# The second routing table made after step 4, first table read whole, projections by four, last projection by halves

**Profile.** How to read it: one execution, slowest core, us unless ns; L and a number is a source line. 1 busy time by engine, 2 the same in 40 slices (tenths; PEclk the granted TensorE clock), 3 DMA queues, 4 the chain that set the end, 5 groups by cost and what they waited for, 6 DMA issues and landing times.

```text
span 82.1 us, 1289 instructions; the slowest of 8 cores (80.3 to 82.1 us)
## 1 busy us (share of the span) xinstructions
PE 69.3 (85%) x378; PEld 33.2 (40%) x378; DVE 45.1 (55%) x176; ACT 31.9 (39%) x80; POOL 32.8 (40%) x58
## 2 busy tenths in 40 slices
PE   0019999978499999999499999999988999999950
PEld 0004666867376333363134244243323244344240
DVE  4688644532986979359705708537254318357320
ACT  6006432334031335654527426246261237037030
POOL 6156000202140260042899263059999996000000
PEclk9999999999999999999999999999999999999999
DMA  0510399760000000169611597999900000010002
GB/s 25 102 27 14 92 213 179 144 154 12 0 0 0 0 0 16 73 143 243 185 24 64 192 32 160 271 239 229 217 12 0 0 0 8 0 57 7 0 0 64
DMA packets 8359, 6.56 MB, mean 80 GB/s; under 512 B 3488, under 2 KB 6304, under 8 KB 8352
## 3 DMA queue, kind: packets, MB, share of 16 engines
q1 hardware_dynamic: 8192, 6.41, 36.2%
q10 hardware_dynamic: 160, 0.07, 0.3%
HBM read 6.14 MB, written 0.33 MB: 79 GB/s over the span
## 4 chain that ended last, share of the span: by engine, by line
PE 72%; POOL 8%; DVE 6%; DMA 4%; issue 4%; ACT 3%; SPq 0%; DVEq 0%; ACTq 0%; POOLq 0%
PE bank L811 18%; PE bank L846 12%; PE bank L819 11%; PE bank L693 8%; PE bank L816 4%; DMA xs<-in_x 4%; PE bank L833 4%; POOL y_buf L346 3%; POOL xd L341 3%; PE bank L797 2%; PE bank L720 2%; PE bank L708 2%; POOL y_buf L352 1%; PE bank L699 1%; PE bank L860 1%
## 5 line engine op out<-in xcount | busy, mean ns | idle before, releaser
L652 DVE TENSOR_TENSOR g_buf<-s_buf,bank 128x512 f32<-128x512 f32 x32 | 22.0, 688 | 20.5 <-ACT s_buf L445 19.2
L811 PE MATMUL bank<-xst,w_in 64*128 64x512 f32 x64 | 32.5, 642 | 0.0
L445 ACT ACTIVATE s_buf<-bank 128x512 f32<-128x512 f32 x32 | 19.1, 598 | 22.4 <-PE bank L811 22.4
L819 PE MATMUL bank<-xd,w_in 64*128 64x512 f32 x52 | 23.6, 606 | 0.5 <-POOL xd L341 0.5
L341 POOL TENSOR_TENSOR xd<-xst,disp 128x512 f32<-128x512 f32 x13 | 16.3, 1274 | 8.1 <-DMA disp<-dispatch 8.1
L811 PEld LDWEIGHTS bank<-xst,w_in 64*128 64x128 f32 x64 | 11.9, 199 | 11.4 <-issue 11.3
L846 PE MATMUL bank<-g_buf,w 128*64 128x512 f32 x52 | 12.5, 604 | 0.0
L819 PEld LDWEIGHTS bank<-xd,w_in 64*128 64x128 f32 x52 | 8.7, 186 | 5.0 <-issue 3.3
L816 PE MATMUL bank<-xst,w_in 64*128 64x512 f32 x12 | 8.2, 808 | 0.0
L708 PE MATMUL bank<-ident,xn 128*128 128x128 f32 x4 | 1.8, 463 | 5.9 <-DVE xn L549 5.9
L846 PEld LDWEIGHTS bank<-g_buf,w 128*64 128x64 f32 x52 | 3.2, 136 | 8.6 <-DVE g_buf L652 5.0
(11 more groups left out here) (111 smaller groups left out, 80.8 us busy)
## 6 DMA issues: line engine op xcount, KB each, us to landing
disp<-dispatch SPq DMA_DIRECT2D x14, 128.0 KB, 3.8
w_in<-in_L_ffn_w SPq DMA_DIRECT2D x4, 256.0 KB, 7.7
disp<-dispatch SPq DMA_DIRECT2D x2, 512.0 KB, 11.6
disp<-dispatch SPq DMA_DIRECT2D x2, 384.0 KB, 7.8
w<-in_L_ffn_w SPq DMA_DIRECT2D x1, 512.0 KB, 7.1
disp<-dispatch SPq DMA_DIRECT2D x2, 256.0 KB, 8.9
xs<-in_x SPq DMA_DIRECT2D x2, 128.0 KB, 2.8
out<-o_buf SPq DMA_DIRECT2D x1, 128.0 KB, 1.7
```

Source lines behind the costliest of these rows:

```text
L445: nc.scalar.activation(s_buf[:, done % S_BUFS, :], ps_h1[done % TRIPLE][:, :], ACT.Silu).then_inc(silu_done, 1)
L652: nc.vector.tensor_tensor(g_buf[:, n % G_BUFS, e, :], s_buf[:, done % S_BUFS, :], ps_h2[done % TRIPLE][:, :], ALU.mult).then_inc(hidden_ma ...
L811: nc.tensor.matmul(ps_h1[done % TRIPLE][:, :], w_in[halves[1 - e], k, e, :], xst[halves[1 - e], q, :], start=True, stop=True).then_inc(h1_ ...
L819: nc.tensor.matmul(ps_h2[done % TRIPLE][:, :], w_in[own, k, e, :], xd[own, (scaled(n) - 1) % XD_BUFS, :], start=True, stop=True).then_inc( ...
```

**Old kernel.**

| what | value |
|---|---|
| device time, median of 3 | 83.46 us (83.14 to 83.88) |
| the profiled execution's own time | 83.87 us |
| its span, slowest core (core 1) | 82.1 us (cores 80.3 to 82.1) |
| TensorE matmul busy | 69.3 us, 85% |
| VectorE, ScalarE, GpSimd busy | 45.1, 31.9, 32.8 us |
| share of the chain that ended last on TensorE, on GpSimd | 72%, 8% |
| one GpSimd multiply of 128x512 (L341, L346) | 1274, 1271 ns |
| one ScalarE copy of a 128x512 bank (L437) | 598 ns |
| last chain: ScalarE copy of 256 columns (L472), VectorE add (L687) | 0.39, 0.29 us |
| ScalarE's issue of the second table's write (L433) | at 40.82 us |
| GpSimd's first multiply with the second table (L341) | at 46.70 us, after 1.68 us of waiting for its read |
| granted TensorE clock | 0.998 to 1.0 on every core |

**Computes.**

```python
# x: (32, 16, 16, 64); per image a conv block on the channel covariance, then a mixture of 16 experts
x = x + conv_ref(layernorm_c(x), ...)          # covariance, Newton iterations, two convs, sigmoid gate
t = x.reshape(32, 256, 64)
tn = layernorm(t)
logits = einsum('bsd,de->bse', tn, gate_w) + gate_b
top_probs, top_idx = top_k(softmax(logits), 2); top_probs /= sum(top_probs)
dispatch = sum(one_hot(top_idx, 16) * top_probs[..., None], axis=-2)     # (b, s, 16)
h1 = einsum('bsd,edh->bseh', tn, w1)           # 16 experts, 64 -> 128
h2 = einsum('bsd,edh->bseh', tn, w2)
expert_out = einsum('bseh,eho->bseo', silu(h1) * h2, w3)                 # 128 -> 64
out = t + einsum('bseo,bse->bso', expert_out, dispatch)
```

**Change tried.**

- TensorE expands step 4 ahead of `transpose_dispatch(1)` and `project_plain(2)`; GpSimd scales step 4 ahead of the second table's `weights`, and ScalarE does `silu(4)` ahead of `keep_dispatch(1)`.
- SyncE reads the whole first table, its plain part (k 0 to 2) last, and then the whole second table. Before, the plain part stood between the second table's second and third parts.
- From step 5 on TensorE expands three or four steps in a row and then projects four in a row; `g_buf` has 8 buffers in place of 6. Before, two were expanded and two projected.
- GpSimd scales steps 3 to 11, then weighs and adds the plain steps, then scales 12 to 15, then adds the plain sum to the first pair's.
- All plain projections use bank 6, each after the copy of the one before.
- The last projection is one matmul for each half of the rows, each with a semaphore of its own. ScalarE copies the upper half (64 rows, 512 columns), VectorE the lower in two pieces; TensorE turns the two halves apart and adds them in PSUM (64 rows contracted each time), the lower after both upper ones are complete.

```diff
 NEWTON = 3
 PLAIN = 3
 TRIPLE = 3
-G_BUFS = 6
+G_BUFS = 8
 S_BUFS = 4
 XD_BUFS = 4
 EPS_C, EPS_T = 1e-6, 1e-5
...
         dispatch_psum = bank[7][0:E * J, 0:P]
-        def plain_psum(n):
-            return bank[6 + n // 2]
+        plain_psum = bank[6]
         acc_psum = [bank[6], bank[7]]
         ps_r = bank[6]
...
                     for two in range(2):
                         sp.dma_start(disp[halves[two], q, own, :], dispatch_v[two, q, own, :].partition_broadcast(HALF)).then_inc(disp_in[q][i], 16)
-            read_table(0, range(EP - PLAIN))
-            read_table(1, (0, 1))
-            read_table(0, (EP - PLAIN,))
-            read_table(1, (2, 3))
+            for q in range(PAIRS):
+                read_table(q, range(len(DISPATCH_PARTS[q])))
             sp.wait_ge(o_made, 1)
             sp.dma_start(out_v[:, 0, :], o_buf[:, 0, :]).then_inc(o_out[0], 16)
             sp.wait_ge(o_left, 1)
...
             weights(0)
             token_inverse(1, 0)
             scale(3)
+            scale(4)
             weights(1)
-            for n in range(4, EP):
+            for n in range(5, EP):
                 scale(n)
-            scale(8)
-            scale(9)
+            for n in range(EP, 12):
+                scale(n)
             weigh(0)
             weigh(1)
-            scale(10)
             add(1)
             weigh(2)
-            scale(11)
             add(2)
-            scale(12)
+            for n in range(12, STEPS):
+                scale(n)
             pool.wait_ge(acc_kept, 1)
             pool.wait_ge(summed, PLAIN - 1)
             nc.gpsimd.tensor_tensor(acc[:, 0, :], acc[:, 0, :], y_buf[:, 0, :], ALU.add).then_inc(summed, 1)
-            for n in range(13, STEPS):
-                scale(n)
         @block.scalar
         def _(act):
...
             def keep_plain(n):
                 act.wait_ge(y_made, n + 1)
-                nc.scalar.activation(y_buf[:, n, :], plain_psum(n)[:, :], ACT.Copy).then_inc(y_kept, 1)
+                nc.scalar.activation(y_buf[:, n, :], plain_psum[:, :], ACT.Copy).then_inc(y_kept, 1)
             def silu(n):
                 for e in range(2):
...
             keep_plain(1)
             share(1)
             silu(3)
+            silu(4)
             keep_dispatch(1)
             keep_plain(2)
-            silu(4)
             silu(5)
             for n in range(6, STEPS):
                 silu(n)
-                if n == 9:
+                if n == 11:
                     act.wait_ge(projected, scaled(EP - 1))
                     nc.scalar.activation(acc[:, 0, :], acc_psum[0][:, :], ACT.Copy).then_inc(acc_kept, 1)
-            act.wait_ge(projected, scaled(STEPS - 1))
-            for own, kept in zip(columns, (acc_left, acc_right)):
-                nc.scalar.activation(acc[:, 1, own], acc_psum[1][:, own], ACT.Copy).then_inc(kept, 1)
+            act.wait_ge(projected_upper, 1)
+            nc.scalar.activation(acc[halves[0], 1, :], acc_psum[1][halves[0], :], ACT.Copy).then_inc(acc_upper, 1)
         @block.vector
         def _(dve):
...
             for n in range(3, STEPS):
                 for e in range(2):
                     hidden(n, e)
-                if n == 13:
+                if n == 15:
                     finish_first(0)
                     finish_first(1)
+            dve.wait_ge(projected_lower, 1)
+            for own, kept in zip(columns, (acc_left, acc_right)):
+                nc.vector.tensor_copy(acc[halves[1], 1, own], acc_psum[1][halves[1], own]).then_inc(kept, 1)
             for i, (turned, done) in enumerate(((last_left, o_left), (last_right, o_right))):
                 own = slice(i * J // 2 * C, (i + 1) * J // 2 * C)
                 dve.wait_ge(turned, 1)
...
                 if n == 0:
                     pe.wait_ge(logits_kept, 1)
-                elif n < PLAIN - 1:
+                else:
                     pe.wait_ge(y_kept, n)
-                else:
-                    pe.wait_ge(logits_kept, 2)
-                    pe.wait_ge(dT_kept, PAIRS)
                 for e in range(2):
-                    last = nc.tensor.matmul(plain_psum(n)[halves[e], :], w3[:, 2 * n + e, :], g_buf[:, n % G_BUFS, e, :], start=True, stop=True)
+                    last = nc.tensor.matmul(plain_psum[halves[e], :], w3[:, 2 * n + e, :], g_buf[:, n % G_BUFS, e, :], start=True, stop=True)
                 last.then_inc(y_made, 1)
             def project(n):
                 q, k = divmod(n, EP)
                 pe.wait_ge(hidden_made, 2 * n + 2)
+
                 if n == PLAIN:
-                    pe.wait_ge(y_kept, PLAIN - 1)
+                    pe.wait_ge(y_kept, PLAIN)
                 if n == EP:
-                    pe.wait_ge(y_kept, PLAIN)
                     pe.wait_ge(dT_kept, PAIRS)
                 begin = n in (PLAIN, EP)
                 for e in range(2):
-                    last = nc.tensor.matmul(acc_psum[q][halves[e], :], w3[:, 2 * k + e, :], g_buf[:, n % G_BUFS, e, :], start=begin, stop=(k == EP - 1))
+                    last = nc.tensor.matmul(acc_psum[q][halves[e], :], w3[:, 2 * k + e, :], g_buf[:, n % G_BUFS, e, :], start=begin, stop=(n == EP - 1))
                 last.then_inc(projected, 1)
             def untranspose():
...
                     last = nc.tensor.transpose(ps_r[:, j * P:(j + 1) * P], acc[:, 0, j * P:(j + 1) * P], ident[:])
                 last.then_inc(acc_T, 1)
-            def untranspose_last(i):
-
-                pe.wait_ge((acc_left, acc_right)[i], 1)
+            def project_last(half):
+
+                n = STEPS - 1
+                pe.wait_ge(hidden_made, 2 * n + half + 1)
+                nc.tensor.matmul(acc_psum[1][halves[half], :], w3[:, 2 * (EP - 1) + half, :], g_buf[:, n % G_BUFS, half, :],
+                                 start=False, stop=True).then_inc((projected_upper, projected_lower)[half], 1)
+
+            def untranspose_last(half, i):
+
                 for j in range(J // 2):
                     at = i * TOK // 2 + j * P
-                    last = nc.tensor.matmul(ps_last[i][:, j * C:(j + 1) * C], acc[:, 1, at:at + P], eye[:], start=True, stop=True)
-                last.then_inc((last_left, last_right)[i], 1)
+                    last = nc.tensor.matmul(ps_last[i][:, j * C:(j + 1) * C], acc[halves[half], 1, at:at + P], eye[halves[half], :],
+                                            start=(half == 0 and j == 0), stop=(half == 1 and j == J // 2 - 1))
+                return last
             pe.wait_ge(ident_ready, 1)
             pe.wait_ge(eyes_made, 5)
...
             logits(1)
             project_plain(1)
             expand(3)
+            expand(4)
             transpose_dispatch(1)
             project_plain(2)
-            expand(4)
             expand(5)
-            project(3)
-            project(4)
-            for n in range(6, STEPS, 2):
-                expand(n)
-                expand(n + 1)
-                project(n - 1)
+            expand(6)
+            expand(7)
+            for n in range(3, 7):
                 project(n)
+            for n in range(EP, STEPS, 4):
+                for m in range(n, n + 4):
+                    expand(m)
+                for m in range(n - 1, n + 3):
+                    project(m)
                 if n == 12:
                     untranspose()
-            project(STEPS - 1)
-            untranspose_last(0)
-            untranspose_last(1)
+            project_last(0)
+            project_last(1)
+
+            pe.wait_ge(hidden_made, 2 * STEPS)
+            pe.wait_ge(acc_upper, 1)
+            for i in range(2):
+                untranspose_last(0, i).then_inc(upper_turned, 1)
+
+            pe.wait_ge(upper_turned, 2)
+            pe.wait_ge(acc_left, 1)
+            untranspose_last(1, 0).then_inc(last_left, 1)
+            pe.wait_ge(acc_right, 1)
+            untranspose_last(1, 1).then_inc(last_right, 1)
 _INS = ['x', 'L0_conv_w1', 'L0_conv_b1', 'L0_conv_w2', 'L0_conv_b2', 'L0_ffn_gate_w', 'L0_ffn_gate_b',
```

More of the change, by code:

```diff
@@ L193, in build @@
         y_made, y_kept, weighed, summed = sem("y_made"), sem("y_kept"), sem("weighed"), sem("summed")
-        projected, acc_kept, acc_left, acc_right, acc_T, last_left, last_right = sem("projected"), sem("acc_kept"), sem("acc_left"), sem("acc_right"), sem("acc_T"), sem("last_left"), sem("last_right")
+        projected, projected_upper, projected_lower, acc_kept, acc_upper, upper_turned, acc_left, acc_right, acc_T, last_left, last_right = (
+            sem("projected"), sem("projected_upper"), sem("projected_lower"), sem("acc_kept"), sem("acc_upper"), sem("upper_turned"), sem("acc_left"), sem("acc_right"),
+            sem("acc_T"), sem("last_left"), sem("last_right"))
         o_half, o_made, o_left, o_right = sem("o_half"), sem("o_made"), sem("o_left"), sem("o_right")
```

**After the run.** The edit cost 4.0% of the run time.

The changed kernel took 86.97 us (median of 4, 86.77 to 87.58) against 83.67 us for the kernel before beside it: ratio 1.0395, 95% interval 1.0322 to 1.0468. It is 3.3 us slower, where 2.6 us faster was forecast.

A forecast was written before the change was run, and what follows sets the result against it. TensorE was taken to bound the kernel from 40 us on, expanding and projecting almost without a gap. The sum was 83.46 - 0.9 - 1.0 - 1.6 + 0.9 = 80.9 us, range 79.8 to 82.8.

The forecast's parts named there:

- 0.9 us at the transpose: TensorE idled 0.62 and 0.45 us around the second table's transpose; step 4's expansion, its tokens ready, fills that: 0.9 us gained.
- 1.0 us for fewer changes between expanding and projecting: On TensorE each round loses 0.34 us to changes; six rounds behind step 4 become three: 1.0 us gained.
- 1.6 us for a wait on GpSimd that would go: GpSimd stood 4.27 us before the plain part, scaling steps 10 to 12 late; reading it earlier removes TensorE's 1.6 us.
- 0.9 us at the end: Turning the sum by halves takes sixteen instructions, not eight at 1.12 us; the copy gives back 0.2 us: 0.9 us lost.
- The rival that was named: Second table written 1.3 us later, read behind 768 KB; steps 8 to 12 scaled late, TensorE idle 4 us: 84.9 us; slower 0.07.
- What was set against it: Against that slower case: step 8 is expanded only at about 52 us, 5 us behind its arrival before.

**Why the prediction was wrong.**

The forecast was 80.9 us; measured were 86.97 us. Its sum had three gains (0.9 us at the transpose, 1.0 us for fewer changes between expanding and projecting, 1.6 us for a wait on GpSimd that would go) and one loss (0.9 us at the end).

**The main cause: TensorE, expanding four steps in a row, wants the second pair's scaled tokens before GpSimd can have them.** The step that failed is the third, that the 1.6 us of waiting would go. It grew to 4.4 us on the slowest core, 2.8 us before steps 10 and 11 and 1.6 us before step 12. The forecast asked when step 8 and step 12 are wanted and not when step 10 is. A run of two reached steps 10 and 11 at 58.4 us, behind the projections of steps 7 and 8; a run of four starts at 52.35 us, works steps 8 and 9 in 3.6 us and wants step 10 at about 56 us. Its part of the table stands behind 768 KB of plain part wherever that is read, and GpSimd scaled it from 57.20 us in the changed kernel (56.67 us before, when GpSimd stood waiting for the plain part first).

- With the plain part's read left out, and GpSimd weighing the plain steps with other entries, step 10 was scaled from 53.72 us, the waiting fell from 4.3 to 1.5 us (median of the cores), and the time to 84.16 us, 2.8 us less.
- With the runs of four alone on the kernel before, table and end untouched, the waiting was 3.2 us in place of 1.3, and the time 85.56 us, ratio 1.0237 (1.0155 to 1.0319). All of that waiting is before steps 10 and 11. TensorE's rounds grew by what the times of steps 10 and 11 give; the rest of the loss is not explained.
- With the turn of the second table and the order of the reads both put back, step 8 was scaled at 47.02 us, as early as before the change, and the kernel still took 85.81 us. Of 4.3 us of waiting 3.1 stayed: 1.5 us before step 10 and 1.6 us before step 12. So the late arrival of the first parts, which is what the change shows most plainly (50.55 us in place of 46.70), accounts for some 1.2 us of the waiting; the rest hangs on the order in which TensorE asks and GpSimd works.

**The second wait, 1.6 us before step 12.** The forecast had step 12 scaled near 61 us and wanted near 62. GpSimd does 6.4 us of plain work behind step 11, and step 11 was late itself, so step 12 was scaled from 66.04 to 67.28 us, while TensorE had ended its projections at 65.80. It is a matter of pace: from the start of step 11's expansion TensorE is back for step 12 after 5.4 us (60.41 to 65.80 us), and GpSimd has it ready only after 6.9. Seven of the eight cores waited 1.6 us there, and all eight did with the turn put back and with turn and reads put back. Without the plain read step 12 was scaled from 62.58 us, and all cores still waited, 0.9 to 1.65 us. With the runs of four alone on the kernel before, the plain work stands between steps 9 and 12: no core waited before step 12, and the wait before steps 10 and 11 was 3.2 us in place of 2.7 (median of the cores). Placing step 12 ahead of all plain work was not tried.

**The rival that was named came true, though "slower" had been given only 0.07.** It had the table written 1.3 us later and read behind the plain part, with 4 us of TensorE idle, for 84.9 us. The idle time was 4.4 us, so its size was nearly right. But the span grew by 3.1 us where this rival had 1.4, and the other 1.7 us are 0.4 us more of idle time, 0.55 us more at the end, and 0.75 us of the gain at the transpose that the slowest core did not get. What was set against it, that step 8 is wanted 5 us after its arrival before, looked at step 8 alone, and even there 0.5 us was left (scaled by 51.82 us, wanted at 52.35). The write was issued 2.2 us later (43.06 against 40.82 us): step 4's scaling, put ahead of the weights on GpSimd, first waited 1.41 us for its own part, and the turning and the copy then stood behind step 4's work on TensorE and ScalarE for 0.9 us more. Then it took 4.1 us, not 1.8, since 32 KB share the DMA engines with the reads of the first table. With only the second table's turn put back ahead of step 4, the write was issued at 40.10 us and took 6.0 us, landing at 46.1 us, and the first multiply began at 50.53 us as before the edit. The Trainium skill, "DMA: Bandwidth & Descriptors", section "Issuing engines are not separate DMA queues", has it that DMAs from different engines end on the same 16 DMA engines and interleave; by that rule a write that ScalarE issues shares its engines with SyncE's reads. The traces agree that it is slowed: over all cores it took 1.8 to 2.3 us in the five kernels in which no read of the plain part was under way, and 2.8 to 6.1 us in the three in which one was. On the slowest cores of those three it landed at 46.1 to 47.7 us, when the reads' traffic had fallen away, so a queue of its own did not bring it through ahead of them.

**The end cost 1.45 us and not 0.9.** From the start of step 15's projection to the end of the span it is 6.55 us against 5.1 us. The forecast let half of the copy hide behind the lower half's matmul. Both halves run side by side and end together, so nothing hid: the copy of 64x512 takes 0.60 us against 0.39 us for 128x256, and turning by halves takes 2.31 us against 1.12. On some cores it takes more, because the clock falls in it: 2.81 us on one whose granted clock was 0.61 and then 0.50 in the last two microseconds of the turning. With the old end put back the kernel took 84.69 us, 2.3 us less than the changed one; 1.45 us of that are seen in the trace.

**Of the gains that were forecast one came whole and one in part.** A round of four without waits took 10.65 us, 24 passes of 0.43 us and 0.33 us more; a round of two had taken 5.50 us, 12 passes and 0.34 us. So the cost of a round was right, and three rounds fewer are 1.0 us. The Trainium skill, "TensorEngine Tiling (Array Packing)", section "Tiling Modes", says that changing the tiling mode drains TensorE; the 0.33 us a round, with two changes in it, agree with that. The other gain was 0.9 us at the second table's transpose, from step 4's expansion filling two gaps, its tokens being ready. From the projection of plain step 1 to the first block of four it is 11.7 us in the changed kernel, 12.0 us with the turn put back, and 12.45 us with the runs of four alone on the kernel before (medians of the cores). So 0.8 us were gained, and only 0.3 us of them hang on step 4's place. The gap of 0.45 us did not come back with the turn: what differs there is that all plain projections use bank 6, so the third no longer waits until the turned table is copied out of bank 7. On three cores of the run with the fours alone the trace names that copy as what ended the gap. And step 4's tokens were not ready: on six of the eight cores GpSimd waited 0.3 to 1.9 us for its part. On the slowest core that wait was 1.41 us and the stretch 12.0 us; its first block starts at 48.76 us against a median of 47.74, so that core keeps almost nothing of the gain.

The tally of the slowest cores: waiting +2.8 (4.4 less 1.58), fewer rounds -1.0, end +1.45, and -0.15 left over for the transpose and all else: 3.1 us, which is the spans' 85.2 less 82.1.

**What to carry to other kernels.**

Grouping work on the busiest engine to save changes of mode also moves forward the time at which it asks for the inputs of the later members of a group; go through every member and put the time at which its supply is ready beside it, not only the first of each group. Bytes that are read ahead of what is wanted cost the same wherever ahead they stand, and reordering only moves the wait; a small write that other reads depend on should not be issued while a long read is under way. Splitting the last copy in halves by rows gained nothing here, where both halves are finished at the same time.

**What the runs showed of the hardware that was not expected.**

- A 32 KB write to DRAM took 1.8 us where the core's DMA engines moved little else (at most 36 GB/s in the two microseconds behind its issue), and 4.1, 5.7 and 6.0 us while another engine's queue was reading 768 KB more (slowest core of each kernel; over all cores 1.8 to 2.3 and 2.8 to 6.1 us).
- A wait of TensorE of 1.91 us on one core was followed by a granted clock of 0.50, the level of 1.2 GHz, for two full microseconds and parts of two others; 8 expanding instructions took 2.17 and 1.73 us in place of 1.22 and 1.14. That TensorE has these two levels, and is held at the lower one when it has been idle, is what the Trainium skill, "TensorE: Matmul & The Clock Gate", section "What's actually happening", says. The rows agree: the clock reads 1.00 during the wait and 0.50 after it. So a wait can cost more than its length: with the old order of reads five cores showed it, and that kernel had the longest median of all, 87.85 us.
- The five cores had waited 1.70 to 2.40 us. The other three of that run had waited 1.65, 1.68 and 2.58 us and kept their clock at 1.0, so which core is hit can't be read from the length of its wait alone.
